# Attention scores as three products of rounded parts, with the low parts made by VectorE

## The diff under test

The queries and keys, until now kept in float32, are kept as a high part (rounded to `F32R`) and a low part (the difference, rounded). A score is the sum of three products, high by high, high by low and low by high, in place of one float32 product. ScalarE copies a head from PSUM twice: the queries alone, whole, for the chosen keys, and queries and keys as the high part. VectorE then subtracts that high part from PSUM to give the low part, and only then is the bank free. The latent keys, before loaded into `at_qk` by a transfer of their own, are split by VectorE from the copy that is on the chip for the values (two operations, twice in a batch). The semaphores of the early stages are freed, with a barrier, before the attention.

```diff
-    qk = sb("at_qk", [P, QUAD + 2 * STEP, T])
+    qk = [sb(f"at_qk_{k}", [P, QUAD + 2 * STEP, T], F32R) for k in ("high", "low")]
+    q_whole = sb("at_q_whole", [HD, QUAD, T])
 # SyncE
-                if renew:
-                    sp.wait_ge(s_ps, UNITS * (i + 1))
-                    load_shared(b + 1, g % 2)
 # VectorE
+            def split_shared(b, s):
+                wait(dve, s_ps, UNITS * (QUADS * b - 1 + s) if isinstance(b, int) else UNITS * QUADS * b - UNITS * (1 - s))
+                dve.wait_ge(tok_in, 32 * (b + 1))
+                slot = SHARED + STEP * s
+                nc.vector.tensor_copy(qk[0][:, slot, :], latT[:]).then_inc(shared_high, 1)
+                dve.wait_ge(shared_high, 2 * b + s + 1)
+                nc.vector.tensor_tensor(qk[1][:, slot, :], latT[:], qk[0][:, slot, :],
+                                        ALU.subtract).then_inc(shared_ready[s], 1)
+
+            def head_low(q, s, h):
+                dve.wait_ge(heads_high, QUAD * q + h + 1)
+                pair = slice(h, h + SHARED + STEP * s + 2, SHARED + STEP * s + 1)
+                nc.vector.tensor_tensor(qk[1][:, pair, :], HM[h].rearrange("p (a n) -> p a n", a=2), qk[0][:, pair, :],
+                                        ALU.subtract).then_inc(heads_ready, 1)
...
                     if u == 5:
                         chosen_back(i)
+                    if u >= 4 and not last:
+                        head_low(i + 1, 1 - s, u - 4)
+                    if u == 7 and g >= 2 and more(i):
+                        split_shared(b + 1, g % 2)
 # ScalarE
             def head(q, s, h):
                 act.wait_ge(heads_ps, QUAD * q + h + 1)
-                step = SHARED + STEP * s + 1
-                nc.scalar.activation(qk[:, h:h + step + 1:step, :], HM[h].rearrange("p (a n) -> p a n", a=2),
-                                     ACT.Copy).then_inc(heads_ready, 1)
+                pair = slice(h, h + SHARED + STEP * s + 2, SHARED + STEP * s + 1)
+                nc.scalar.activation(q_whole[:, h, :], HM[h][0:HD, 0:T], ACT.Copy)
+                nc.scalar.activation(qk[0][:, pair, :], HM[h].rearrange("p (a n) -> p a n", a=2),
+                                     ACT.Copy).then_inc(heads_high, 1)
 # TensorE
-                nc.tensor.matmul(out, qk[:, h, t * P:(t + 1) * P], qk[:, base:base + h + 2:h + 1, 0:n], start=True,
-                                 stop=False)
+                for j, k in ((0, 0), (0, 1), (1, 0)):
+                    nc.tensor.matmul(out, qk[j][:, h, t * P:(t + 1) * P], qk[k][:, base:base + h + 2:h + 1, 0:n],
+                                     start=(j == 0 and k == 0), stop=False)
...
                     last = nc.tensor.matmul(M[1][h * KEEP:(h + 1) * KEEP, 0:T], ksel[:, h * KEEP:(h + 1) * KEEP],
-                                            qk[0:HD, h, :], start=True, stop=True)
+                                            q_whole[:, h, :], start=True, stop=True)
...
                         pe.wait_ge(ksel_in, 16 * (i + 1))
+                        pe.wait_ge(heads_high, QUAD * (i + 1))
 # between the stages
+            nc.clear_and_free_semaphores(st.sems)
+            nc.all_engine_barrier()
             attention(nc, a, st, ctx)
```

More of the change, by code:

```diff
@@ L80, in sem @@
     def sem(name):
-        return ctx.enter_context(nc.semaphore(name))
+        st.sems.append(nc.alloc_semaphore(name))
+        return st.sems[-1]
     tmp = ExitStack()
@@ L861, in attention @@
     tok_in = sem("at_tok_in")
-    shared_in = [sem(f"at_shared_in{s}") for s in range(2)]
+    shared_high = sem("at_shared_high")
+    shared_ready = [sem(f"at_shared_ready{s}") for s in range(2)]
     in_split = sem("at_in_split")
@@ L880, in attention @@
     k_roped = sem("at_k_roped")
+    heads_high = sem("at_heads_high")
     heads_ready = sem("at_heads_ready")
@@ L944, in load_inputs @@
                 sp.dma_start(latT[:], st.d_kvT[ds(b, 1)].rearrange("b c n -> c (b n)")).then_inc(tok_in, 16)
-            def load_shared(b, s):
-                sp.dma_start(qk[:, SHARED + STEP * s, :], st.d_kvT[ds(b, 1)].rearrange("b c n -> c (b n)"))\
-                    .then_inc(shared_in[s], 16)
             def load_ksel(q):
@@ L979, in _ @@
             load_inputs(0)
-            load_shared(0, 0)
-            load_shared(0, 1)
             load_ksel(0)
@@ L1153, in _ @@
             split_nq(0)
+            split_shared(0, 0)
+            split_shared(0, 1)
             rest(0, 0)
+            for h in range(QUAD):
+                head_low(0, 0, h)
             unit_max(0, 0, 0)
@@ L1314, in scores @@
                 if u == 0:
-                    pe.wait_ge(shared_in[s], 16 * (i // QUADS + 1))
+                    pe.wait_ge(shared_ready[s], i // QUADS + 1)
                 wait(pe, p_ready, UNITS * i + u - 1)
@@ L2099, in dram @@
             return nc.dram_tensor(f"d_{name}", shape, F32, kind="Internal").ap()
+        st.sems = []
         st.psum = ctx.enter_context(nc.psum_tensor("psum", [P, 8, 512], F32))
```

## What the kernel has to compute

```python
B, T, C, N_HEAD, NOPE, ROPE_D, KEEP = 32, 256, 128, 16, 32, 64, 32
def _attn(q, k, v, causal):
    s = einsum('bhqd,bhkd->bhqk', q, k) / sqrt(q.shape[-1])
    if causal:
        s = where(tril(ones((Tq, Tk))), s, finfo.min)
    return einsum('bhqk,bhkd->bhqd', softmax(s), v)

q  = concatenate([nq @ w_dq_nope, rope(nq @ w_dq_rope)], -1)      # per head, 96 wide
k1 = concatenate([ckv @ w_dk_nope, rope(x @ w_krope / N_HEAD)], -1)   # latent keys
kw = concatenate([.., rope(..)], -1)                              # window keys, x @ w_wink
a1 = _attn(q, k1, v1, causal=True)
a2 = _attn(q, ks, vs, causal=False)                               # 32 chosen keys
a3 = _attn(q, kw, vw, causal=True)
out = g[:, 0] * a1 + g[:, 1] * a2 + g[:, 2] * a3
```

## Baseline

| | us |
|---|---|
| time, median of 3 runs (lowest, highest) | 4614.74 (4612.84, 4618.07) |
| profiled execution: its own time | 4618.3 |
| span of its trace | 4616.5 |
| TensorE busy (its weight loads) | 4319.5 (3308.5) |
| VectorE busy | 3325.4 |
| ScalarE busy | 3201.3 |
| GpSimd busy | 1820.3 |

### Its profile

The page is one execution under the profiler, slowest core; times in us unless marked ns, Lnnn a source line. Parts: engine busy times, 40 slices in busy tenths (PEclk is TensorE's granted clock), DMA queues, the critical chain, the costliest instruction groups (busy, mean ns, idle before and its releaser), DMA issues. The chain is left out here.

```text
span 4616.5 us, 94772 instructions
## 1 busy us (share of the span) xinstructions
PE 4319.5 (94%) x28214; PEld 3308.5 (72%) x28214; DVE 3325.4 (72%) x7728; ACT 3201.3 (69%) x6955; POOL 1820.3 (39%) x2790
## 2 busy tenths in 40 slices
PE   3579999999999999999999969999999999999997
PEld 3457777777777777777777758887888788778877
DVE  6647777777777777777777757777777877787761
ACT  3457777777777777777777757676766677767752
POOL 1117776777767776777677730000000000000000
PEclk8679999999999999999999989999999999999999
DMA  4460000000000000000000000000000000000006
GB/s 120 121 189 24 20 23 21 24 18 24 21 22 23 20 23 21 24 19 23 22 22 23 20 26 0 0 0 19 0 0 0 19 0 0 0 1 0 0 30 190
DMA packets 205990, 132.93 MB, mean 29 GB/s; under 512 B 22257, under 2 KB 193121, under 8 KB 205921
## 3 DMA queue, kind: packets, MB, share of 16 engines
q1 hardware_dynamic: 196304, 129.79, 9.8%
q10 hardware_dynamic: 9616, 2.31, 0.3%
HBM read 80.41 MB, written 51.64 MB: 29 GB/s over the span
## 5 line engine op out<-in xcount | busy, mean ns | idle before, releaser
L1057 DVE TENSOR_REDUCE at_nmax<-psum 128x2 f32<-128x256 f32 (+1 forms) x1024 | 562.9, 550 | 514.4 <-PE psum L1321 514.4
L1319 PE MATMUL psum<-at_qk 128*128 128x256 f32 (+1 forms) x2048 | 913.0, 527 | 6.6 <-ACT at_prob L1169 0.3
L1178 ACT ACTIVATE at_high<-psum 128x256 f16<-128x256 f32 (+1 forms) x1024 | 513.1, 501 | 369.4 <-PE psum L1336 369.4
L1722 DVE TENSOR_TENSOR mo_h_low<-mo_h,mo_h_high 128x1024 fp32r<-128x1024 f32 x512 | 628.4, 1227 | 191.9 <-ACT mo_h_high L1632 181.9
L1169 ACT ACTIVATE at_prob<-psum,at_nmax 128x128 f32<-128x128 f32 (+1 forms) x2048 | 752.2, 427 | 1.7 <-DVE at_nmax L1057 1.6
L1630 ACT ACTIVATE mo_h<-psum,mo_bias 128x512 f32<-128x512 f32 x1024 | 682.4, 700 | 82.9 <-PE psum L1897 50.6
L1604 POOL TENSOR_TENSOR mo_fresh_mv<-mo_fresh_var,mo_minus_half 128x4 f32<-128x4 f32 x63 | 63.6, 1009 | 1558.1 <-DVE mo_fresh_var L1771 1558.0
L1065 DVE SCALAR_TENSOR_TENSOR at_low<-psum,at_high 128x256 f16<-128x256 f32 (+1 forms) x1024 | 567.5, 554 | 90.9 <-ACT at_high L1178 43.8
L1336 PEld LDWEIGHTS psum<-eye,at_prob 128*128 128x128 f32 x3072 | 367.6, 141 | 229.6 <-issue 126.9
L1336 PE MATMUL psum<-eye,at_prob 128*128 128x128 f32 x3072 | 502.8, 273 | 0.0
L1639 ACT ACTIVATE mo_yT<-psum,mo_b 128x512 f32<-128x512 f32 x256 | 176.8, 690 | 403.7 <-PE psum L1906 400.2
(11 more groups left out here) (241 smaller groups left out, 10131.8 us busy)
## 6 DMA issues: line engine op xcount, KB each, us to landing
d_o<-at_o SPq DMA_DIRECT2D x128, 128.0 KB, 1.9
fi_o<-d_o SPq DMA_DIRECT2D x16, 1024.0 KB, 5.9
d_vs<-se_vals SPq DMA_DIRECT2D x8, 1056.0 KB, 6.1
at_vsel<-d_vs SPq DMA_DIRECT2D x128, 66.0 KB, 1.8
at_qk<-d_kvT SPq DMA_DIRECT2D x64, 128.0 KB, 2.1
d_ks<-se_keysT SPq DMA_DIRECT2D x8, 768.0 KB, 6.4
at_ksel<-d_ks SPq DMA_DIRECT2D x128, 48.0 KB, 1.7
tk_x<-x SPq DMA_DIRECT2D x8, 512.0 KB, 5.4
```

The costliest lines, as they stand in the source:

```text
L1057: nc.vector.tensor_reduce(nmax[:, u, :], S[u % 2][:, 0:2 * unit_keys(u)].rearrange("p (a k) -> p a k", a=2), AX.X, ALU.max, negate=True).t ...
L1178: nc.scalar.activation(high[:, u % 2, 0:n], PT[u % 2][:, 0:n], ACT.Copy, scale=WEIGHT_SCALE).then_inc(high_ready, 1)
L1319: nc.tensor.matmul(out, qk[:, h, t * P:(t + 1) * P], qk[:, base:base + h + 2:h + 1, 0:n], start=True, stop=False)
L1722: nc.vector.tensor_tensor(hs[1][:, e % 2, tiles], h[:, tiles], hs[0][:, e % 2, tiles], ALU.subtract).then_inc(h_low[k], 1)
```

## Timing with the edit

The kernel now needs 5.6% more time.

The changed kernel takes 4874.31 us (median of 4 runs, 4872.49 to 4875.41), the kernel before beside it 4615.84 us: 258 us slower, ratio 1.056, 95% interval 1.0542 to 1.0578. The span of its trace is 4873.6 us.

The account below looks back on a forecast made before the run. It took TensorE as setting the pace, with longer bank hand-overs making it wait: 3.3 - 0.6 - 1.4 = 1.3 us per quad, times 128 about 165 us, plus a few us. Forecast 4780 us, range 4640 to 4880.

Parts of the forecast that it names:

- right in direction: Whole kernel: the change was predicted to make it slower, chance 0.78, against same 0.05 and faster 0.17.
- TensorE set the pace before: Attention stretch before the change: TensorE is the limit, busy 983 of 1000 us, against VectorE 740 and ScalarE 769.
- The hand-over: PSUM bank shared by three heads: each of three hand-overs grows 1.1 us, 3.3 per quad, 0.6 of it hidden.
- the saving on TensorE: Score products: three rounded ones replace one float32 product, saving 0.36 us a head, 1.4 per quad, at most 185 us.
- both terms of the sum: Per quad: hand-overs add 3.3 us less 0.6 hidden, cheaper products take off 1.4, net 1.3 us.
- The rival: TensorE's other queued work covers the hand-overs, most of the 1.4 us stays: about 4490 us; faster given 0.17.
- VectorE and ScalarE stay under the time of a quad: Added copies and subtractions: ScalarE goes from 14.2 to 15.8 us per quad, VectorE 13.7 to 16.4, both under 18.5.

## Looking back

### Why the prediction was right in direction, and what it sized wrongly

The main cause: a PSUM bank that three heads of a quad use in turn is held longer. (A quad is four heads; there are 128 of them.) Before the change one ScalarE copy (0.60 us) freed it; now a copy of the queries (0.37 us), the copy of the high part (0.59 us) and VectorE's subtraction (0.68 us) come one after the other before TensorE may turn the next head into it. With VectorE's subtraction moved off the bank, same work otherwise, the kernel took 4695.2 us in place of 4874.3; with the copy of the queries gone as well, 4675.2. So taking the longer hold away brings 199 of the 258 us.

Why a hold of the bank reaches the end, the traces show. The head turns, the hand-overs, the window keys in the same bank, their copy and GpSimd's rotations (the rotary embedding of keys and queries, 16 operations a quad) form a loop that closes once per quad. In the changed kernel:

```profile
1202.45 0.33 PE L1328 MATMUL psum<-eye,at_q_tok 128*128 128x128 f32 x1 [0.54 <-POOL at_q_tok L1001]
...
1213.88 0.46 POOL L996 TENSOR_TENSOR at_k_sin<-at_k_tok,sin 128x128 f32<-128x128 f32 x1 [7.20 <-ACT at_k_tok L1206]
...
1222.76 0.72 POOL L1001 TENSOR_TENSOR at_q_tok<-at_q_cos,at_q_sin 128x256 f32<-128x256 f32 x1
...
1223.53 0.33 PE L1328 MATMUL psum<-eye,at_q_tok 128*128 128x128 f32 x1 [0.76 <-POOL at_q_tok L1001]
```

Head 0 is turned at 1202.45; at 1213.88 GpSimd, idle for 7.20 us, gets the copy of the window keys and begins to rotate; its last rotation ends at 1223.48, and at 1223.53 head 0 of the next quad is turned. From the starts and ends in each trace, as means over quads 21 to 110 (us per quad):

| kernel | quad | head 0's turn to the first rotation | rotations | last rotation to the next head 0 |
|---|---|---|---|---|
| before | 18.52 | 9.13 | 9.34 | 0.06 |
| changed | 20.46 | 10.91 | 9.49 | 0.06 |
| subtraction off the bank | 19.09 | 9.34 | 9.69 | 0.06 |
| that, and no copy of the queries | 18.80 | 8.88 | 9.86 | 0.06 |
| changed, with one float32 product again | 20.59 | 11.08 | 9.46 | 0.06 |

In each of them the loop is the whole quad. Of the 1.94 us by which a quad grew (248 us in 128 quads), 1.78 lie between head 0's turn and the first rotation, where the bank is handed over.

- That TensorE set the pace before, at 983 of 1000 us, was only half of it. Already in the kernel before the loop was as long as the quad, and the weight load of head 0's turn waited for the rotation in 113 of 128 quads, if only for 0.24 us each. So work taken off TensorE could bring little: with the hold as before and the cheaper products, TensorE was busy 912 of 1000 us, and of the 0.88 us a quad that the products save, the way from head 0's turn to the first rotation became 0.25 us shorter. After the change TensorE is busy 867 of 1000 us, and its idle time ahead of the head turns is 355 us in place of 9. The wait of the weight loads in the trace of before (what ended it, us, times):

```profile
  POOL at_q_tok L1003: 27.2, 113
```

- The hand-over was named as the place, and its added 1.1 us per head, 3.3 per quad less 0.6 hidden, came to 346 us in all. The idle time ahead of the head turns grew by the same 346 us. That agreement is partly luck: the trace shows a direct wait for VectorE at two hand-overs of the three, 267 us, and the rest, 87 us, as a wait for the queries' rotation on GpSimd. And the wait is not the price at the end, which was 199 us.
- The step that was mis-sized is the saving on TensorE. It was taken as 0.36 us a head, 1.4 us per quad, up to 185 us. Start to start the three products take 0.78 us for 512 columns and not three times 0.23, because the first takes 0.31; for 256 columns they save 0.07 us and not 0.12. That makes 0.22 us a head, 113 us in all. The trace of before had it: the first of three products of a projection, right behind the turn of the weights, took 0.31 us to the start of the second.

```profile
1201.46 0.48 PE L1258 MATMUL psum<-w_q_high,at_nq_high 96*128 96x512 f32 x1
1201.77 0.39 PE L1258 MATMUL psum<-w_q_high,at_nq_low 96*128 96x512 f32 x1
```

- Besides, even that saving was counted as if TensorE were still the limit. With the float32 product put back and all else as changed the kernel took 4888.4 us, 14 us more: of the 113 us 14 reach the end, or up to 69 if the clock is allowed for (an estimate: in the attention TensorE stood at 1.2 GHz for 13 us in that run and for 123 in the changed kernel, at half speed). In the loop a quad grew by only 0.13 us. So both terms of the sum were too large, 346 us of hold against 199 to 260 (below), and 185 us of saving against 14 to 69. That 4874 us came out inside 4640 to 4880, and only just, is in part luck: the errors worked against each other.
- The rival, that the queued work of TensorE covers the hand-overs, fell: the head turn stood still for VectorE in all 256 hand-overs of heads 1 and 2, for 1.04 us on average (267.4/256).
- That VectorE and ScalarE stay under the time of a quad was right (822 and 750 us of 1000). But 58 us over the kernel before remain when the hold is as before (44 us in the execution that was traced). The table says where: head 0's turn to the first rotation is 0.25 us shorter than before, and the rotations are 0.52 us longer, together 35 us in 128 quads. The first step of the rotations runs beside a subtraction of VectorE in 126 of 128 quads, in the changed kernel as in this one. Where the subtraction reads PSUM, that step takes 459 ns on average; where it reads both operands from SBUF, 751. In the execution traced:

```profile
1215.56 1.16 POOL L996 TENSOR_TENSOR at_k_sin<-at_k_tok,sin 128x128 f32<-128x128 f32 x1 [4.96 <-ACT at_k_tok L1206]
...
1215.71 0.68 DVE L1123 TENSOR_TENSOR at_qk_low<-at_qk_high 128x512 fp32r<-128x512 f32 x1
```

  So most of what remains comes from the way in which the subtraction was moved off the bank: in the changed kernel it reads PSUM. By the loop the hold itself costs more than 199 us: the way from head 0's turn to the first rotation is 2.03 us a quad longer in the changed kernel than with the hold as before, 260 us in 128 quads. How much of it came by way of the clock, no run shows; it is at most 56 us (an estimate: TensorE stood at 1.2 GHz for 123 us in the changed kernel's attention and for 10 with the hold as before).
- Freeing the bank is not enough where the low part is needed soon after. With the bank freed by one whole copy and both parts made from that copy in SBUF, all computed, the kernel took 4842.5 us: TensorE waited no more for VectorE at the bank, and 156 us for the low part at the first scores of the next quad.

### What to carry to other kernels

When a second engine is to read a PSUM bank before it is free, the price is its time on the chain to the next write into that bank, not its share of that engine's busy time: list what holds the bank, in order, and what stands in the queue of the engine that waits. Time taken off a busy engine is worth only what is left once the wait for that chain has been paid; a run with the old instruction put back alone prices it, if the clock is the same in both. Freeing the bank early moves the wait to the next user of the result if that user comes soon, and a subtraction moved from PSUM to SBUF is not the same load when GpSimd works beside it. Before taking a busy engine for the limit, look for a chain that closes once per round: if the first work of a round starts the moment the chain's last piece ends, as it did here within 0.06 us, no round can be shorter than the chain, whatever the busy shares say.

### What the runs showed of the hardware that was not expected

- A rounded product right behind a product of another type takes some 0.08 us longer to the start of the next: the first of the three takes 0.31 us against 0.23 and 0.24 for 512 columns, 0.20 against 0.12 and 0.12 for 256. It is not that it is the first into its place: in the trace of before the first product of the queries took 0.31 us behind the turn of the weights (1201.46 to 1201.77) and 0.23 right behind the rounded products of the window keys (1217.41 to 1217.64).
- TensorE's granted clock fell in the changed kernel about once in four quads, for instance to 0.50 (1.2 GHz) from 1023.0 to 1026.4 us, after 4 us in which TensorE had been busy for 1.7; in the whole attention it stood there for 123 us. In the kernel before that was 5 us, with the float32 product put back 13, and with one product of three 356.
- A VectorE operation on two SBUF operands varies much while GpSimd is at work. The subtraction of the maximum (`at_off`, 128 x 256) took 425 to 1080 ns in the changed kernel, and the subtraction of two SBUF tensors of 512 columns 641 to 1223 ns, where the one that reads PSUM took 650 to 694:

```profile
L1133 DVE TENSOR_TENSOR at_off<-at_s,at_max x128: 425/772/1080, 343.5 to 2940.9; 128x256 f32<-128x256 f32 x128
L1123 DVE TENSOR_TENSOR at_qk_low<-psum,at_qk_high x512: 650/691/694, 322.9 to 2933.1; 128x512 fp32r<-128x512 f32 x171
```

```profile
L1124 DVE TENSOR_TENSOR at_qk_low<-at_whole,at_qk_high x512: 641/692/1223, 323.6 to 2898.0; 128x512 fp32r<-128x512 f32 x171
```

  (Columns: least, median and greatest ns; the first two are of the changed kernel, the third of the one with the parts made in SBUF.) GpSimd is stretched as well. With both operands of the subtraction in SBUF and no copy of the queries, the first step of the rotations took up to 1163 ns, where it took 448 to 461 before; in each of the 96 quads in which it was stretched it ended 0.32 us after the subtraction, and in the other 30 in which the two overlapped the subtraction was stretched in its place, to 836 to 904 ns. The Trainium skill, page "SBUF — State Buffer", section "SBUF: two separate sides", says that VectorE and GpSimd share one pair of SBUF ports under a lock, held for a whole instruction, and that a VectorE operation with two SBUF inputs takes that lock against a GpSimd operation that reads SBUF. The traces agree: the operations with two SBUF inputs vary, the one with a PSUM input does not, and of two that overlap one keeps its time and the other waits for it.
